# First MLP of a two-layer transformer block: the sum of squares on TensorE instead of Pool

### What is the reference?

```python
def _L0_ffn_ref(x, w_gate_up, w_proj):
    wq_gu = ternary_quant(w_gate_up)              # 2 x 1024 rows of 256
    gu = jnp.einsum('bsd,hd->bsh', x, wq_gu)
    gate, up = jnp.split(gu, 2, axis=-1)
    h = jax.nn.silu(gate) * up                    # 1024 wide
    hn = rms_norm(h)                              # h * rsqrt(mean(h*h) + eps)
    wq_p = ternary_quant(w_proj)
    return jnp.einsum('bsh,dh->bsd', hn, wq_p)
...
x = _layernorm(x + _L0_ffn_ref(x, L0_ffn_w_gate_up, L0_ffn_w_proj), axis=-1)
```

### Which lines change?

TensorE adds the squares of a group over blocks and partitions together. Each time four blocks have been squared, a "sums" step makes four matmuls with a 128 x 32 tile of ones, one for each block, and each writes its own 32 partitions of bank 7, so that all 128 rows of the bank hold partial sums; two such steps fill a group. ScalarE copies the bank to `total` (step "total", piece 1 of the projection), and the inverse goes from piece 0 to piece 3, with the scale divided by 32 for the repeated rows. The turns of x and the inverse now share bank 4 alone. VectorE's addition of the first projected tile waits until piece 3 and is done together with that of the second. Pool has none of this work left. The squares have eight slots instead of four. Three semaphores of a branch elsewhere are also merged into one (`gen_part`), and are left out of the diff.

```diff
-            m.square = sb("square_h", [P, 4, T], F32)
+            m.square = sb("square_h", [P, 2 * HU, T], F32)
...
+                if m >= 7 and (m - 7) % HU == 0 and (m - 7) // HU < BLOCKS // HU:
+                    steps.append(("sums", (m - 7) // HU))
...
-                    if piece == 0:
+                    if piece == 1:
+                        steps.append(("total", g))
+                    if piece == 3:
                         steps.append(("inverse", g))
                         if g:
                             steps.append(("ln", g - 1))
...
-        mlp_ring = Ring((4, 7))
+        mlp_ring = Ring((4,))
+        SQ0_BANK = 7
...
+                elif kind == "sums":
+                    n, = a
+                    g, half = divmod(n, 2)
+                    pe.wait_ge("mh_sq_act", HU * (n + 1))
+                    if half == 0:
+                        pe.wait_ge("mh_total", g)
+                    for j in range(HU):
+                        m = e.matmul(bank[SQ0_BANK][j * HP:(j + 1) * HP, :], const[:, C_ONE:C_ONE + HP], M.square[:, n % 2 * HU + j, :],
+                                     start=half == 0, stop=half == 1, skip_group_check=True)
+                    m.then_inc(signals["mh_sq_sum"], 1)
                 elif kind == "inverse":
                     g, = a
-                    pe.wait_ge("mh_total", mlp_total(g * MB + MB - 1))
+                    pe.wait_ge("mh_total", g + 1)
...
-                    if hb == 0:
-                        if g >= 2:
-                            act.wait_ge("mi_sum", g - 1)
-                        out = M.total[:, g % 2, :]
-                    else:
-                        act.wait_ge("mh_total", mlp_total(b - HRING) if b >= HRING else 0)
-                        out = M.square[:, b % HRING, :]
-                    e.activation(out, h, ACT.Square).then_inc(signals["mh_sq_act"], 1)
+                    act.wait_ge("mh_sq_sum", b // HU - 1)
+                    e.activation(M.square[:, b % (2 * HU), :], h, ACT.Square).then_inc(signals["mh_sq_act"], 1)
+                elif kind == "total":
+                    g, = a
+                    act.wait_ge("mh_sq_sum", 2 * (g + 1))
+                    act.wait_ge("mi_sum", g - 1)
+                    e.activation(M.total[:, g % 2, :], bank[SQ0_BANK], ACT.Copy).then_inc(signals["mh_total"], 1)
...
-                                 bias=rms_eps[:, :], scale=1.0 / MLP).then_inc(signals["mi_root"], 1)
+                                 bias=rms_eps[:, :], scale=1.0 / (MLP * HP)).then_inc(signals["mi_root"], 1)
...
-                elif kind == "project" and a[1] % 2:
-                    g, n = a[0], a[1] // 2
-                    at = g * GRP + n
+                elif kind == "project" and a[1] % 2 and a[1] > 1:
+                    for n in ((0, 1) if a[1] == 3 else (a[1] // 2,)):
+                        at = a[0] * GRP + n
...
-                elif kind == "split":
-                    b, = a
-                    g, hb = divmod(b, MB)
-                    if hb:
-                        pool.wait_ge(*mlp_squared(b))
-                        if hb == 1:
-                            pool.wait_ge(*mlp_squared(b - 1))
-                        else:
-                            pool.wait_ge("mh_total", mlp_total(b - 1))
-                        e.tensor_tensor(M.total[:, g % 2, :], M.total[:, g % 2, :], M.square[:, b % HRING, :], ALU.add).then_inc(signals["mh_total"], 1)
```

More of the change, by code:

```diff
@@ L68 @@
 ln_stat ln_aggr ln_std ln_rstd ln_x
-mx_turn mx_hi mx_lo mh_sum mh_gate mh_dve mh_hi mh_sq_act mh_lo mh_total mi_sum mi_root mi_inv my_sum my_added
+mx_turn mx_hi mx_lo mh_sum mh_gate mh_dve mh_hi mh_sq_act mh_lo mh_total mh_sq_sum mi_sum mi_root mi_inv my_sum my_added
 ra_turn ra_xT rq_sum rv_sum rq_bias rv_copy rq_cos rq_sin rq_rot rq_turn rq_hi rq_lo
@@ L72 @@
 sc_square sc_sum sc_head sc_all sc_bound sc_root sc_bits sc_ratio sc_power sc_factor sc_highest w_scaled b_scaled ao_xb
-gen_in gen_sum gen_max gen_neg gen_turn gen_hi gen_rest gen_mid gen_lo gen_out gen_shift
+gen_in gen_sum gen_max gen_neg gen_turn gen_part gen_lo gen_out gen_shift
 a_sum a_exp w_sum w_copy a_turn a_recip a_out ao_turn ao_aT ao_sum ao_added
@@ L929, in mlp_squared @@
             return "mh_sq_act", m + 1
-        def mlp_total(m):
-            return m - m // MB
         def mlp_pe(pe):
@@ L1143, in mlp_dve @@
                     ln_apply(dve, LN_GROUP[stage] + g, g % 2, g * GRP, GRP)
-                elif kind == "project" and a[1] % 2:
-                    g, n = a[0], a[1] // 2
-                    at = g * GRP + n
[L1147 to L1153, removed]
+                elif kind == "project" and a[1] % 2 and a[1] > 1:
+                    for n in ((0, 1) if a[1] == 3 else (a[1] // 2,)):
+                        at = a[0] * GRP + n
+                        xt = x[:, at, :]
+                        dve.wait_ge("my_sum", at + 1)
+                        dve.wait_ge("mi_inv", a[0] + 1)
+                        e.scalar_tensor_tensor(out=xt, in0=bank[5 + at % 2][:, 0:D], scalar=M.inv[:, a[0] % 2, n:n + 1], in1=xt,
+                                               op0=ALU.mult, op1=ALU.add).then_inc(signals["my_added"], 1)
+                        dve.wait_ge("my_added", at + 1)
+                        ln_stats(dve, stage, a[0] % 2, n, at, ln_free(stage, a[0]))
         def mlp_pool(pool):
-            e, M = pool.e, mlp[0]
             for kind, *a in mlp_order.steps:
@@ L1369, in mlp_over @@
             engine.wait_ge("mi_root", SEGS)
-            engine.wait_ge("mh_total", (MB - 1) * SEGS)
+            engine.wait_ge("mh_total", SEGS)
             engine.wait_ge("w_scaled", 2)
@@ L1666, in shifts_dve @@
                 dve.wait_ge("gen_out", 16 * u)
[L1667 to L1672, removed]
+                e.tensor_copy(A.shift[:, 0, :], turned).then_inc(signals["gen_part"], 1)
+                dve.wait_ge("gen_part", 3 * u + 1)
+                e.tensor_tensor(A.shift_rest[:, :], turned, A.shift[:, 0, :], ALU.subtract).then_inc(signals["gen_part"], 1)
+                dve.wait_ge("gen_part", 3 * u + 2)
+                e.tensor_copy(A.shift[:, 1, :], A.shift_rest[:, :]).then_inc(signals["gen_part"], 1)
+                dve.wait_ge("gen_part", 3 * u + 3)
                 e.tensor_tensor(A.shift[:, 2, :], A.shift_rest[:, :], A.shift[:, 1, :], ALU.subtract).then_inc(signals["gen_lo"], 1)
```

### What does the profiler show before the change?

One profiled execution on the slowest core, in us unless ns is written; L12 is line 12 of the kernel. 1 busy time (PEld: TensorE's weight loads), 2 busy tenths in 40 slices (PEclk: granted clock), 3 DMA queues, 4 the chain that ended last, 5 costly groups with the idle time before them and its releaser, 6 DMA issues.

```text
span 1399.3 us, 22807 instructions
## 1 busy us (share of the span) xinstructions
PE 1240.8 (89%) x8528; PEld 591.6 (42%) x8548; DVE 741.4 (53%) x1503; ACT 955.2 (68%) x1428; POOL 438.8 (31%) x368
## 2 busy tenths in 40 slices
PE   5769988999789899799979989988989998969998
PEld 2336555565546466556512212212222222235665
DVE  2238887878669898878800123321330122057776
ACT  5214444434277787333389998999899999958885
POOL 4414554545044344575560000000000000034552
PEclk9889999999999999999989999999999999999999
DMA  9896889998210000013211111111000000000001
GB/s 253 137 124 122 129 147 143 130 135 125 31 42 1 1 1 1 1 60 112 85 33 41 44 39 30 31 31 31 23 24 23 24 24 23 1 1 8 26 30 61
DMA packets 74148, 81.45 MB, mean 58 GB/s; under 512 B 8368, under 2 KB 62256, under 8 KB 74032
## 3 DMA queue, kind: packets, MB, share of 16 engines
q1 hardware_dynamic: 74032, 79.93, 29.2%
HBM read 54.73 MB, written 25.17 MB: 57 GB/s over the span
## 4 chain that ended last, share of the span: by engine, by line
PE 32%; ACT 10%; issue 8%; POOL 4%; DVE 4%; another core or an unknown queue 1%; SPq 0%; DMA 0%; ACTq 0%; POOLq 0%; DVEq 0%
PE psum L1723 12%; ACT prob L1760 7%; PE psum L1711 6%; PE psum L1261 4%; POOL prob L1513 4%; PE psum L1231 3%; PE psum L1746 2%; PE psum L1732 1%; PE psum L1241 1%; DVE x L384 1%; PE psum L1739 1%; DVE oT L1779 1%; PE psum L979 1%; PE psum L1249 0%
## 5 line engine op out<-in xcount | busy, mean ns | idle before, releaser
L1760 ACT ACTIVATE prob<-psum 128x1024 f32<-128x1024 f32 x512 | 476.8, 1139 | 26.1 <-PE psum L1711 24.8
L1723 PE MATMUL psum<-prob,v_all 128*32 128x512 f32 x2048 | 279.0, 617 | 1.4 <-issue 1.4
L1711 PE MATMUL psum<-q_stack,k_stack 51*128 51x512 f16 x1024 | 177.3, 392 | 26.9 <-ACT prob L1760 13.1
L1358 POOL TENSOR_TENSOR hidden<-gate 128x512 f32<-128x512 f32 x64 | 75.1, 1173 | 272.0 <-ACT gate L1282 267.2
L1711 PEld LDWEIGHTS psum<-q_stack,k_stack 51*128 51x128 f16 x1024 | 39.6, 94 | 278.9 <-ACT prob L1760 257.5
L1779 DVE COPY oT<-psum 128x512 f32<-128x512 f32 x32 | 22.1, 692 | 228.2 <-PE psum L1723 228.2
L959 PE MATMUL psum<-xT,w_first 128*128 128x512 f16 x512 | 121.4, 382 | 9.5 <-ACT gate L1000 4.9
L1169 POOL TENSOR_TENSOR total<-total,square_h 128x512 f32<-128x512 f32 x56 | 81.8, 1461 | 127.3 <-ACT square_h L1020 118.2
L718 DVE TENSOR_TENSOR scored<-psum,decay 128x512 f32<-128x512 f32 x128 | 85.5, 683 | 28.5 <-PE psum L558 28.2
L460 POOL TENSOR_TENSOR tq_diff<-tq_mag,tq_raw 128x512 f32<-128x512 bf16 x8 | 9.3, 1166 | 277.3 <-DVE tq_mag L451 277.3
L525 PE MATMUL psum<-xT,w_qkvu 128*128 128x512 f32 x128 | 69.1, 671 | 9.5 <-DMA w_qkvu<-in_w_qkvu 9.4
(11 more groups left out here) (184 smaller groups left out, 2178.7 us busy)
## 6 DMA issues: line engine op xcount, KB each, us to landing
parts_dram<-parts SPq DMA_DIRECT2D x32, 384.0 KB, 3.8
q_stack<-parts_dram SPq DMA_DIRECT2D x96, 128.0 KB, 9.3
k_stack<-parts_dram SPq DMA_DIRECT2D x96, 128.0 KB, 10.0
parts_dram<-parts SPq DMA_DIRECT2D x32, 256.0 KB, 2.8
q_stack<-parts_dram SPq DMA_DIRECT2D x96, 64.0 KB, 2.1
k_stack<-parts_dram SPq DMA_DIRECT2D x96, 64.0 KB, 2.1
xT<-in_xT SPq DMA_DIRECT2D x8, 512.0 KB, 8.6
x<-in_x SPq DMA_DIRECT2D x4, 1024.0 KB, 12.1
```

Source lines behind the costliest of these rows:

```text
L1358: e.tensor_tensor(M.hidden[:, b % HRING, :], gate, gate, ALU.mult).then_inc(signals["re_h"], 1)
L1711: m = e.matmul(pairs[r][:, h * N:(h + 1) * N], A.k_stack[head_rows(h), s, pair, kb * P:(kb + 1) * P], A.q_stack[head_rows(h), s, pair, th ...
L1723: m = e.matmul(bank[OUT_BANK][j * HP:(j + 1) * HP, :], v_all[:, b * TB + kb, unit * HU + j, :], A.prob[:, n % 3 * 2 + j // 2, j % 2 * N:(j ...
L1760: e.activation(A.prob[:, buf, :], pairs[k % 3][:, :], ACT.Exp, scale=SCORE_SCALE).then_inc(signals["a_exp"], 1)
```

### What were the times without the change?

| | before |
|---|---|
| median of three runs | 1405.56 us |
| lowest, highest | 1397.38, 1410.78 us |
| the profiled execution, its own time | 1401.06 us |
| its span in the trace | 1399.3 us |
| granted TensorE clock, mean | 0.968 |
| TensorE busy | 1240.8 us (89%) |
| VectorE busy | 741.4 us (53%) |
| ScalarE busy | 955.2 us (68%) |
| Pool busy | 438.8 us (31%) |
| Pool's additions of squares, 56 of them | 81.8 us |

### What happened to the run time?

Run time went up by 1.8%.

| | before | after |
|---|---|---|
| median | 1404.11 us (1397.38 to 1410.78, four runs) | 1432.93 us (1428.49 to 1439.39, four runs) |
| ratio after : before | | 1.0185, 95% interval 1.0151 to 1.0219 |
| profiled execution, its own time | 1401.06 us | 1428.49 us |
| its span in the trace | 1399.3 us | 1426.7 us |
| granted TensorE clock, mean | 0.968 | 0.961 |

The kernel became slower by 1.85% on the recorded ratio; the medians lie 28.8 us apart and the profiled spans 27.4 us. The forecast was 1419 us with a range to 1428 us, so the direction was right and the size half of what came. All ratios in this document are of fast runs alone, and one slow run of the changed kernel with a small addition on Pool, 1633.02 us at a mean granted clock of 0.742, is in none of them.

A forecast was written before the change was run, and what follows sets the result against it. TensorE, full in the first MLP, was taken to set the pace. Sums steps 15, idle time -3, addition waits 2 and tail 2 gave 16 us, set down to 14: 1419 us, range 1409 to 1428 us.

The forecast's parts named there:

- 16 sums steps at 1.0 us: First MLP on TensorE: each step of four f32 matmuls costs 1.0 us; fifteen within the stage add 15 us.
- 3 us of them vanish in idle time: TensorE, 460 to 500 us, attention scales prepared: 6.5 us idle absorbs part of the added steps, 3 us off.
- a wait for the addition behind the later inverse: Project piece 4, inverse moved to piece 3: TensorE waits 0.3 us in each of seven groups, 2 us.
- 2 us from the tail: Last group, no expand fills the gap: the sixteenth sums step and the wait for the addition cost 2 us.
- Pool is behind nothing here: First MLP: nothing waits behind Pool, so taking 56 additions off it was given no term of its own.
- The step from 16 us down to 14 us: VectorE's splits, no longer slowed by Pool's additions, should loosen the idle stretch further: likeliest loss 14 us, not 16.
- The forecast's rival: 460 to 500 us: Pool's additions hold VectorE back, all idle time closes; some 8 us left, 1412 us; within 1%: 0.51.

### Why the prediction had the direction and missed the size

The prediction said: TensorE is full in the first MLP, so 16 sums steps at 1.0 us on it make the kernel slower; 3 us of them vanish in idle time, 2 us come from a wait for the addition behind the later inverse, 2 us from the tail; 16 us in all, set down to 14. Measured were 28.8 us between the medians and 27.4 us between the profiled spans. Between the first transpose of x in the MLP and the last projection of the rotary stage behind it were 27.9 us more, and the terms below are parts of these.

**The main cause is the one that was named, the sums steps on a full TensorE.** Put alone into the kernel before, with Pool still doing its additions, they lengthened it by 0.90% (1.0061 to 1.0119), about half of the 1.85%, and the stretch from the first to the last expand (the MLP's first matmuls, 64 blocks of them) by 14.6 us of the change's 17.1 us.

**The price of a step was 0.13 us too low.** The prediction took 1.0 us, the distance from the start of such a step in the ReLU MLP to the next start. The distance between the same events of two whole groups gives 1.13 us (24.73 - 22.48 = 2.25 us for two). The step's start also comes 0.09 us later behind an expand than a projection's does, and the transposes behind it take 0.07 us longer. Over 16 steps this is 2 us.

**The idle time shrank by the 3 us, but the clock took them back.** The prediction took off 3 us where the attention scales are prepared and TensorE stood idle for 6.5 us, and it put nothing for the clock. TensorE's idle time there fell to 3.4 us. But it was now one wait, of the late inverse for the bank of a turn that ScalarE and VectorE had not read yet, and the granted clock was 0.50 from 482 to 488 us and 0.93 from 488 to 494: eight expand matmuls took 3.62 us in place of 1.89 us, and by an estimate from these two rows about 3.4 us were lost. So this group grew from 29.67 to 31.64 us. With the sums steps alone in the kernel before, and the inverse early as before, it took 29.40 us at full clock. With the inverse in bank 7, a wait of 3.8 us stood at the next sums step instead, for ScalarE's root. The late inverse is thus the likely reason for the growth, but it was not moved alone.

**The step that failed most: "Pool is behind nothing here" left out 4.9 us.** The prediction put the work taken off Pool at nothing. But behind the partition all-reduce the next elementwise operation on Pool starts some 7 us late. Before, an addition of squares paid that inside the MLP. The change took all additions away, so the first multiplication of the rotary stage, the one behind the MLP, paid it, with VectorE and TensorE waiting behind it. With one addition of 0.23 us put behind the all-reduce, and nothing else changed, that addition came 6.77 us late, the rotary multiplication was on time, and the stretch from the last projection to the last rotary projection fell from 120.5 to 115.5 us (115.6 before the change). The sum looked only at what the removed additions cost, and not at what they did for others. The Trainium skill, page "GPSIMD Engine Reference", section "2.1 Instruction dispatch", says that the first call to a freshly loaded kernel pays a load of about 6 us that shows as no instruction. The trace agrees in kind: the gap is put down to "issue" each time, and it is longer, with 7.26, 7.16 and 6.77 us. That a load of code fills it was not seen in a trace here.

**A second missing cost: the head, 1.9 us.** The head is the time from the first transpose of x (a "turn") to the first expand. With bank 4 alone for the turns, the second turn of the first group waited 1.87 us for the first. With that turn in bank 7 the head was 3.1 us again, from 5.0.

**The wait for the addition was there, but hidden.** The prediction added 0.3 us to each group. In the change it showed as 0.25 us each time, five times, so this term was sized about right. With the sums steps cut to 16 columns the waits grew from 2.9 to 6.9 us in total, the tail included, so first to last expand fell by only 6.5 us; with the layernorm moved behind the additions as well, a steady group fell from 24.23 to 23.11 us. The later inverse is a second limit just under the first, and taking the sums steps away alone would not bring the old time back.

**The tail was 3.9 us, not 2 us.** The tail is the time from the last expand to the last projection. The prediction charged one sums step and the wait for the addition. Two sums steps fall into it, and TensorE waits 0.25 and 1.67 us for the addition and 0.71 us for the last split, where it waited 1.00 us for Pool's total before. With both steps cut to 16 columns the tail stayed at 16.6 us, as the waits grew by what the steps saved. So the length of the steps does not set it; TensorE waits there for the splits and for the late inverse and addition. With the sums steps alone in the kernel before, and the inverse early, the tail grew by 1.0 us only.

**The step from 16 us down to 14 us was wrong.** It was made because VectorE's splits would be faster with Pool silent. They were, 684 ns in place of 874 ns, and two waits for VectorE in the idle stretch, 1.14 and 1.36 us, were gone; both stayed where Pool still added. But the lower clock took back what was idle there, and in the steady groups VectorE was not what TensorE waited for, so the time did not follow. The forecast's rival had a slip besides: 8 us on 1405.56 us are 1413.6 us and not 1412.

The prediction's 14 us are short of the 27.9 us by 13.9 us: 4.9 us for Pool's late operation, 2.6 us because the sums steps alone cost 14.6 us from first to last expand and not 15 - 3 = 12, 0.5 us because what the change added there beyond them was 2.5 us and not 2, 1.9 us at the head, 1.9 us in the tail and 2 us for the step from 16 to 14, rounded. The parts for Pool and the head were each removed by a run of their own. What lies in the tail and from first to last expand beyond the sums steps is the difference of two kernels, and its parts are read from the traces.

### What carries over to other kernels?

Work that an idle engine does for nothing should not go to the engine that is full, however well it packs there: here four f32 matmuls side by side still cost 1.13 us of TensorE's time, and a steady group with them took 24.73 us whether Pool added the squares or not. Before the last operations of an engine are taken out of a stage, look in the trace for a one-time delay that they pay for a later stage; one tiny operation at a quiet moment can take it over. And price a step by the distance between two whole periods of the loop, not by the distance to the next start alone.

### What did the runs show of the hardware?

- The first elementwise operation on Pool behind a partition all-reduce started 6.8 to 7.3 us late in the eight profiled executions. A memset of 6.9 us in between did not pay it and did not take it away, nor did 136 us of idle time.
- After one wait of TensorE in the middle of the MLP of 3.40 us (the change), 3.79 us (with the inverse in bank 7) or 4.83 us (small sums and a later layernorm), its granted clock fell to about half: 0.50 from 482 to 488 us, 0.51 from 484 to 490 us and 0.53 from 482 to 488 us. With the inverse in bank 7, a sums step then took 1.94 us instead of 1.06 us. Before the change TensorE waited 3.35 us in the same part of the stage and was busy for 2.77 us of the 6 us from 470 to 476 us, and the clock stayed at 1.00. What tells the two apart was not tried.
- VectorE's subtraction of 128x512 elements took 884 ns on average while Pool added in the same stage, and 684 ns with Pool silent.
